# Two-layer sparse graph attention on one core: where GpSimd waits for gathered rows, places of early jobs, and the order of VectorE's work in layer 1

**Profile.** One profiled execution on the slowest core, in us unless ns is written; L12 is line 12 of the kernel. 1 busy time (PEld: TensorE's weight loads), 2 busy tenths in 40 slices (PEclk: granted clock), 3 DMA queues, 4 the chain that ended last, 5 costly groups with the idle time before them and its releaser, 6 DMA issues.

```text
span 1146.5 us, 13437 instructions
## 1 busy us (share of the span) xinstructions
PE 778.8 (68%) x3684; PEld 570.8 (50%) x3684; DVE 680.1 (59%) x2074; ACT 565.8 (49%) x434; POOL 568.4 (50%) x535
## 2 busy tenths in 40 slices
PE   3655656699776875777568745576556766967785
PEld 2532234477554543554446533444435655856664
DVE  7343557688777345445364535545647678677666
ACT  5666676777778777777667565570003011000000
POOL 9107544226755251465666557532227777766400
PEclk9985587789888778777779977877775778878987
DMA  9999999999999999999989975950026011111100
GB/s 323 302 244 402 402 402 407 412 417 403 405 400 403 408 399 418 407 402 384 350 320 386 399 299 204 399 212 10 11 72 250 13 15 22 21 21 18 20 10 20
DMA packets 90511, 298.45 MB, mean 260 GB/s; under 512 B 49210, under 2 KB 52109, under 8 KB 58177
## 3 DMA queue, kind: packets, MB, share of 16 engines
q1 hardware_dynamic: 74496, 289.65, 66.8%
q0 software_dynamic: 15296, 7.86, 3.4%
q10 hardware_dynamic: 640, 0.07, 0.1%
HBM read 299.33 MB, written 6.51 MB: 267 GB/s over the span
## 4 chain that ended last, share of the span: by engine, by line
DMA 36%; PE 21%; issue 12%; DVE 11%; POOL 9%; ACT 7%; DVEq 2%; POOLq 1%; SPq 1%; ACTq 0%
DMA arena<-in_adj 31%; PE psS L929 16%; POOL G L584 9%; ACT arena L651 6%; DVE arena L1264 4%; PE psC L855 3%; DMA G<-table,idx_early 2%; DMA G<-table,idx 2%; PE psA L890 1%; PE psW L883 1%; DMA scores<-acc 1%; SPq L463 1%; DVE room L1293 0%; DVE hp L1286 0%; DVE xs L1301 0%
## 5 line engine op out<-in xcount | busy, mean ns | idle before, releaser
L584 POOL DMA_INDIRECT G<-table,idx x395 | 434.9, 1101 | 363.8 <-issue 233.3
L651 ACT ACTIVATE arena<-arena,minus_half 128x2048 bf16<-128x2048 int32 x252 | 498.1, 1997 | 134.2 <-DMA arena<-in_adj 122.2
L929 PE MATMUL psS<-arena,ident 128*128 128x256 f32 (+1 forms) x1472 | 367.0, 413 | 111.9 <-DVE arena L1264 111.9
L855 PE MATMUL psC<-arena,planes 128*128 128x342 bf16 x1512 | 306.6, 356 | 141.6 <-ACT arena L651 141.4
L929 PEld LDWEIGHTS psS<-arena,ident 128*128 128x128 f32 x1472 | 307.4, 214 | 168.0 <-issue 121.3
L855 PEld LDWEIGHTS psC<-arena,planes 128*128 128x128 bf16 x1512 | 155.6, 109 | 272.0 <-ACT arena L651 143.4
L1264 DVE TENSOR_TENSOR arena<-G,e 128x576 f32<-128x576 f32 (+12 forms) x318 | 216.0, 746 | 42.6 <-PE psS L929 40.7
L1094 DVE MAX8 code<-psC 128x8 f32<-128x342 f32 x63 | 32.8, 520 | 228.0 <-PE psC L855 227.0
L670 ACT ACTIVATE e<-e 128x56 f32<-128x56 f32 (+20 forms) x30 | 8.3, 276 | 225.5 <-DVE e L1240 225.5
L584 POOL DMA_INDIRECT G<-table,idx_early x83 | 85.4, 1029 | 57.9 <-issue 23.7
L594 POOL TENSOR_TENSOR rstd<-var,power 128x4 f32<-128x4 f32 x16 | 16.5, 1035 | 86.2 <-DMA G<-table,idx 34.2
(11 more groups left out here) (193 smaller groups left out, 672.7 us busy)
## 6 DMA issues: line engine op xcount, KB each, us to landing
arena<-in_adj SPq DMA_DIRECT2D x252, 1024.0 KB, 13.8
arena<-in_adj SPq DMA_DIRECT2D x16, 512.0 KB, 14.2
G<-table,idx POOLq DMA_INDIRECT x395, 5.4
arena<-scores SPq DMA_DIRECT2D x9, 512.0 KB, 13.8
acc<-scores SPq DMA_DIRECT2D x7, 512.0 KB, 16.0
table<-wh SPq DMA_DIRECT2D x4, 528.0 KB, 13.4
table<-wh SPq DMA_DIRECT2D x16, 132.0 KB, 9.2
xs<-in_x SPq DMA_DIRECT2D x4, 512.0 KB, 7.6
```

What stands on the lines that cost most here:

```text
L584: pool.indirect_dma_start(out=G[:, (at + k) * ROW:(at + k + 1) * ROW], out_offset=None, in_=tabs[1][0:SPAN, :] if job.early else tabs[job. ...
L651: act.activation(signs[n % SIGNS][:, 0:PART], ring[n % RING].bitcast(I32), ACT.Sign, bias=minus_half[:, :])\
L855: done = pe.matmul(psC[c][:, 0:WIDTH], planes[part * PER_PART + k], signs[n % SIGNS][:, k * WIDTH:(k + 1) * WIDTH], start=(part == 0 and k ...
L929: done = pe.matmul(to[:, 0:n * F], ident[:, :], prod[nth % 2][:, (k - lo) * n * F:(k - lo + 1) * n * F], start=(k == 0), stop=(k == job.co ...
```

**Old kernel.**

| | before |
|---|---|
| median of 3 runs | 1151.45 us (1148.08 to 1151.89) |
| the profiled execution's own time | 1149.5 us |
| its span | 1146.5 us |
| PE / DVE / ACT / POOL busy | 68% / 59% / 49% / 50% of the span |
| mean granted TensorE clock | 0.798 of full |
| DMA from HBM and to it | 299.33 MB read, 6.51 MB written |
| chain of waits, largest shares | DMA 36%, PE 21%, issue 12%, DVE 11%, POOL 9%, ACT 7% |

**Reference program.**

```python
def layer(h, adj, Wh, a1, a2):
    e = leaky_relu((Wh @ a1)[:, None] + (Wh @ a2)[None, :], 0.2)
    attention = softmax(where(adj > 0, e, -9e15), axis=1)
    return elu(attention @ Wh)
h = maximum(layernorm(x), 0); x = x + layer(h, adj, h @ W0.T, ...)
h = maximum(layernorm(x), 0); x = x + layer(h, adj, h @ W1, ...)
```

**Modification.**

1. For jobs 9 to 19, GpSimd no longer waits for a job's rows right after its last gather, but after the first five gathers of the job that follows. The small power operations that stood behind the wait move with it. In layer 1, where this order was in use with three gathers, there are now five.
2. Jobs from the ninth on take four places in the tile `G` in turn; the places are ordered anew, so that the first early job (job 9) lies on job 5 and no longer on job 7, whose weighing it had to wait for.
3. More gathers of a list are issued without asking for its length (`ALWAYS_0`, third number of `LAYER_1`).
4. In layer 1, VectorE makes the list of a later job before it takes the sums of the job before, and weighs the first two chunks of a job before the dense piece instead of after it.

```diff
-ALWAYS_0 = (16, 14, 12, 12, 10, 10, 10, 8, 8, 8, 6, 6, 6, 6, 6, 6)
+ALWAYS_0 = (16, 14, 12, 12, 10, 10, 12, 12, 13, 14, 11, 11, 13, 10, 10, 11)
+FOLLOWED = range(9, 20)
-LAYER_1 = ((1, 23, 12), (0, 28, 14), (3, 24, 14), (2, 15, 8), (4, 22, 12), (7, 17, 10), (5, 19, 10), (6, 18, 10))
+LAYER_1 = ((1, 23, 18), (0, 28, 22), (3, 24, 18), (2, 15, 12), (4, 22, 18), (7, 17, 14), (5, 19, 15), (6, 18, 14))
-PLACES = ((0, 31, 57), (0, 18, 36, 54), (0, 24, 53))
+PLACES = ((0, 31, 57), (0, 61, 18, 36), (0, 24, 53))
...
-                some_slots(j, 0, 3)
+                some_slots(j, 0, 5)
                 if behind:
                     all_in(j - 1)
-                some_slots(j, 3, job.always)
+                    powers_after(j - 1)
+                some_slots(j, 5, job.always)
...
-                gather(j)
-                all_in(j)
-                for i in POW_AFTER.get(j, ()):
-                    power_of(i)
+                gather(j, j - 1 in FOLLOWED)
+                if j not in FOLLOWED:
+                    all_in(j)
+                    powers_after(j)
...
                 score(j)
-                if k >= 1:
-                    scale_1(j - 1)
                 if j + 3 < len(JOBS):
                     make_list_1(JOBS[j + 3].list)
...
+                if k >= 1:
+                    scale_1(j - 1)
+                for at in range(2):
+                    weigh(j, at)
                 if piece < PIECES:
                     dense_piece(PIECES + piece)
                 if piece <= PIECES + 1:
                     dense_take(PIECES + piece - 2)
-                for at in range(len(chunks_of(j))):
+                for at in range(2, every):
                     weigh(j, at)
```

More of the change, by code:

```diff
@@ L594, in power_of, with powers_after, gather @@
                 pool.tensor_tensor(rstd[:, t0:t0 + G4], var[:, t0:t0 + G4], power[:, 0:G4], ALU.pow).then_inc(powered, 1)
-            def gather(j, behind=False):
+            def powers_after(j):
+                for i in POW_AFTER.get(j, ()):
+                    power_of(i)
+            def gather(j, behind):
                 job = JOBS[j]
@@ L1492, in _ @@
             for j in range(ONES, len(JOBS)):
-                k, piece = j - ONES, j - ONES + FRONT
+                k, piece, every = j - ONES, j - ONES + FRONT, len(chunks_of(j))
                 score(j)
-                if k >= 1:
-                    scale_1(j - 1)
                 if j + 3 < len(JOBS):
```

**After the run.** Change in run time: -1.3%.

| | before | after |
|---|---|---|
| median | 1149.88 us (4 runs) | 1134.98 us (1130.95 to 1136.71, 4 runs) |
| ratio | | 0.9865, 95% interval 0.9831 to 0.9899 |
| the profiled execution's own time, its span | 1149.5, 1146.5 us | 1136.71, 1133.8 us |
| layer 1's first gather starts | 851.57 us | 825.42 us |
| from there to the end | 294.9 us | 308.4 us |

The kernel is about 15 us (1.3%) faster; 38 us had been forecast. The last two rows of the table split the 12.7 us between the two profiled spans: the work up to layer 1's first gather ends 26.2 us earlier, and layer 1 itself takes 13.5 us longer.

The account below looks back on a forecast made before the run. The prediction took the stream behind 500 us to be held up by the engines, with VectorE waiting for GpSimd. From 1151.5 us it took 32 us for the stream and 6 us for layer 1: 1113 us, range 1092 to 1136.

Parts of the forecast that it names:

- a change under 2%: Whole kernel: the outcome counted as the same time, given a chance of 0.05, against 0.91 for faster.
- The stream was held up by GpSimd: Stream behind 500 us: VectorE waits 41 us for GpSimd's word; about 5 us of idling goes from each of eleven jobs.
- The forecast's warning: GpSimd's word, held behind five gathers and the next list and place, reaches VectorE later than before; part of the 1162 us case.
- This term: Stream of loads: most of VectorE's 41 us wait goes and loads run near 406 GB/s, a gain of 32 us.
- the microsecond or two: Gathers issued with list lengths asked for later: a gain of a microsecond or two.
- the net is small: 6 us: Layer 1: list fits under the last sums, but two weighings near 3.8 us each precede the dense piece; net gain 6 us.
- the case in which the kernel gets slower: Later word to VectorE, while layer 1 loses 4 us in each of three jobs: 1162 us; slower had chance 0.04.

**Why the direction was right and the size wrong.**

The change made the kernel 15 us faster where 38 us were forecast, 32 in the stream of loads and 6 in layer 1. That is 1.3%, a change under 2%, to which the forecast had given a chance of 0.05. The main cause of that size: the gain in the stream of loads is 26 us, and 13.5 us of it are given back in layer 1, because VectorE's two weighings now stand ahead of its take of a dense block, for which TensorE waits before it may sum anything.

**The stream was held up by GpSimd, whose idling behind each job the change takes away: right.** VectorE had waited 41 us for GpSimd's word between 490 and 770 us and waits for none of it now; the loads went from 358 and 335 GB/s to 394 and 382 GB/s between 500 and 700 us; layer 1's first gather moved from 851.6 to 825.4 us. With the later wait as the only change the kernel took 1121.5 us instead of 1149.7 us, and layer 1 began at 825.1 us, so this part alone is enough. The forecast's warning, that the word about a job's rows would reach VectorE later than before, did not come true: VectorE waits for no such word in that stretch.

**This term was put at 32 us: too large, it measured 26.** The forecast had the loads run at 406 GB/s from 500 to 700 us; they ran at 394 and 382. Behind the wait for GpSimd there stood others. VectorE's wait for TensorE's codes rose from 87.8 to 111.4 us in the same window. The chain of waits, which had gone through GpSimd's gathers, goes through the loads themselves up to 645 us, where the DMA share is 1.02, and behind that mainly through TensorE, whose sums of the early jobs and codes for the stream take turns; there the share is 0.86 (645 to 735 us). For the same reason the parts don't add. With the new places alone, where the first early job no longer waits 12.40 us for its place, the kernel took 1137.7 us, 12 us less than before. Beside the later wait they added nothing: 1122.7 us with both and the extra gathers (VectorE's order in layer 1 left as it was), 1121.5 us with the wait alone. Nor do these two times show the microsecond or two that the forecast gave to the extra gathers, whose length is asked for later. The Trainium skill ("DMA: Bandwidth & Descriptors", section "Anatomy of one DMA — SWDGE (gpsimd) path") fits the duration of a DMA issued from GpSimd as 2.0 us plus its bytes over 436 GB/s, an estimate of 2.1 us for 128 rows of 264 bytes. The kernel before comes near it only in layer 1, where the matrix's loads are over: the median from issue to landing was 2.5 us for 131 gathers between 860 and 1060 us. Beside the stream it was 5.7 and 5.8 us (340 to 640 us), and for that stretch the measurement decides; it is this longer landing that GpSimd idled for.

**In layer 1 "the net is small: 6 us" gained: this step failed; the net was a loss of 13 us.** The forecast had named both effects, the list that fits under the last sums and the weighings ahead of the take that TensorE awaits, but weighed them wrongly, and never added up the second over the jobs. It took TensorE to idle until the first weighed chunk; but in the kernel before it waited longer for takes (33.9 us) than for chunks (24.6 us), so earlier chunks had little to win and a later take much to lose. The runs part them. With the early list alone layer 1 lasted 288 us instead of 295 us: a gain of 7 us. With the weighings ahead of the take as well it lasted 308 us: a cost of 20 us. From the kernel before to the changed one, TensorE's wait for takes grew from 33.9 to 65.9 us over six jobs, and its shorter wait for weighed chunks (24.6 to 8.6 us) didn't pay for that. A weighing ahead of TensorE's go-ahead is time in series; behind it, it would run beside the sums. The granted clock over layer 1 was 0.78 in both kernels. With only VectorE's order in layer 1 put back the kernel took 1122.7 us, and layer 1 lasted 295.2 us, as before, with all of GpSimd's changes still in place.

**The way in which it could have failed was named in part.** The forecast gave layer 1 a loss of 4 us in each of three jobs as part of the case in which the kernel gets slower. That loss, 12 us, is near what came; it came in six jobs, and together with the gain in the stream and not instead of it. The 1162 us given for that case are 10.5 us above the kernel before, less than this loss alone, so the later word that it also named had no price in them. The kernel is still the faster one only because the gain in the stream is the larger of the two.

**The mechanism in one run.** With the take, a copy of 0.2 us, moved ahead of the two weighings, and everything else of the change kept, the kernel took 1101.3 us, and layer 1 lasted 274.6 us instead of 308.4 us. TensorE's waits for takes fell from 65.9 to 16.4 us; its waits for weighed chunks rose from 8.6 to 27.3 us, since it now comes to them sooner. The weighings were never the fault; their place ahead of a signal was. The trace of the changed kernel shows TensorE idle for 14.13 us with two weighed chunks ready, as its next instruction in order, the turning of a list's length, waits for the take. The Trainium skill says the same of the engine ("PSUM — Partial Sum Buffer", section "Engine vs sequencer instructions"): matmuls start and complete in program order. The trace agrees: in none of the six jobs of layer 1 that have a take does a sum start ahead of that turning.

What isn't settled: of the 33.8 us that layer 1 shortened with the take ahead, a part comes with the granted clock, which was 0.83 over layer 1 there and 0.78 in the changed kernel. TensorE's busy time fell from 204.2 to 200.7 us with the same 914 matmuls, so the part in its busy time is 3.5 us, and the rest is idle time. The extra gathers were never run alone. The four runs of the changed kernel spread over 5.8 us (1130.95 to 1136.71 us), and the profiled one is the slowest of them, so the 13.5 us lost in layer 1 and the 20 us of the weighings are good to a few microseconds.

**What to carry to other kernels.**

When two engines each take their work in order, look for the shortest instruction of one that the other awaits, and put it ahead of all longer work that nobody awaits yet; more finished chunks in the buffers are worth nothing while their reader waits for something else. When a wait is taken away, size the gain by the wait that stands behind it, here the loads themselves and behind them TensorE, and don't add the gains of two cures for the same wait. Sum a cost over all the turns of a loop before calling a net small.

**What the runs showed of the hardware.**

- Taking 5.67 us of waiting for gathers away from GpSimd cost the gathers nothing: most are still issued 1.31 us apart (1.01 busy and 0.30 between), and beside the stream (340 to 640 us) the median landing is 5.7 to 5.8 us before and 5.6 to 5.8 us after.
- Gathers of the same size land in 2.5 us (median, 860 to 1060 us, in both kernels), where the matrix's loads are over: over layer 1 the DMA share is 0.18 and 0.17, and 1.02 between 340 and 500 us.
- Four transposes took 1.06 to 1.09 us at the start of layer 1 and 0.60 to 0.61 us later in it, in the kernel before and in the changed one alike. The granted clock over 850 to 920 us was 0.63 in the kernel before, and 0.83 in the next 80 us: the lower of the clock's two levels (1.2 and 2.4 GHz) in part of the one stretch and less of it in the other. In the 80 us ahead of that stretch TensorE was busy for 51 us, at 0.76.
